# Another order of the side work within a period of a fused attention and expert kernel

**Trace summary.** One profiled execution on the slowest core, in us unless ns is written; L12 is line 12 of the kernel. 1 busy time (PEld: TensorE's weight loads), 2 busy tenths in 40 slices (PEclk: granted clock), 3 DMA queues, 4 the chain that ended last, 5 costly groups with the idle time before them and its releaser, 6 DMA issues.

```text
span 846.3 us, 11786 instructions
## 1 busy us (share of the span) xinstructions
PE 769.6 (91%) x3778; PEld 469.8 (56%) x3778; DVE 498.3 (59%) x1265; ACT 454.8 (54%) x909; POOL 397.5 (47%) x266
## 2 busy tenths in 40 slices
PE   2647899999999999999999999999999999999994
PEld 2433656565565656565655657565565657564542
DVE  6666566566666265765666363566667572666422
ACT  2323365665656356666656463665656563654450
POOL 1020257373645446473736346373636556374552
PEclk9957599999999699999999796999999996999995
DMA  5181532607080623516080803408080714316104
GB/s 147 30 195 22 115 77 46 141 18 173 8 176 14 141 51 76 116 43 142 17 171 12 171 20 77 108 16 175 8 177 15 163 27 109 77 37 145 21 4 106
DMA packets 42041, 71.60 MB, mean 85 GB/s; under 512 B 6747, under 2 KB 27995, under 8 KB 41980
## 3 DMA queue, kind: packets, MB, share of 16 engines
q1 hardware_dynamic: 35324, 66.00, 34.5%
q0 software_dynamic: 6144, 4.72, 3.3%
q10 hardware_dynamic: 512, 0.13, 0.1%
HBM read 14.17 MB, written 5.65 MB: 23 GB/s over the span
## 4 chain that ended last, share of the span: by engine, by line
PE 84%; DVE 8%; ACT 3%; DMA 2%; issue 2%; POOL 0%; ACTq 0%; DVEq 0%; SPq 0%; POOLq 0%
PE AV L464 18%; PE SM L431 12%; PE ST L446 8%; PE ST L447 8%; PE XB L401 7%; PE XB L362 5%; PE XB L363 4%; PE XB L364 4%; PE XB L409 4%; PE XB L473 4%; PE XB L508 3%; ACT KM L700 2%; PE ST L452 2%; PE XB L491 2%; DVE causal_scores L944 1%
## 5 line engine op out<-in xcount | busy, mean ns | idle before, releaser
L1242 POOL TENSOR_TENSOR prob_sums<-prob_sums,probs 128x1024 f32<-128x1024 f32 (+3 forms) x112 | 212.7, 1899 | 156.1 <-ACT probs L754 110.0
L754 ACT ACTIVATE probs<-ST 128x512 f32<-128x512 f32 (+3 forms) x320 | 133.4, 463 | 95.3 <-PE ST L452 59.5
L431 PE MATMUL SM<-KM,QM 96*128 96x512 f32 (+3 forms) x384 | 168.5, 444 | 13.9 <-DVE row_max L944 5.9
L944 DVE CUSTOM_DVE_ANT_0 causal_scores<-SM,causal_of_max 128x128 bf16<-128x128 f32 (+3 forms) x256 | 123.7, 489 | 68.6 <-PE SM L431 64.9
L431 PEld LDWEIGHTS SM<-KM,QM 96*128 96x128 f32 x384 | 72.6, 190 | 126.3 <-issue 44.2
L446 PE MATMUL ST<-cross 128*128 128x512 f32 (+3 forms) x384 | 141.0, 375 | 0.8 <-ACT prob_sums L754 0.6
L464 PE MATMUL AV<-probs,v 128*64 128x512 f32 (+3 forms) x640 | 136.3, 506 | 0.0
L447 PE MATMUL ST<-QM,KM 97*128 97x512 f32 (+3 forms) x384 | 133.9, 356 | 0.0
L947 DVE TENSOR_REDUCE row_max_halves<-SM 128x1 f32<-128x512 f32 x128 | 88.3, 690 | 47.7 <-PE SM L431 47.4
L446 PEld LDWEIGHTS ST<-cross 128*128 128x128 f32 x384 | 75.6, 197 | 33.8 <-issue 22.5
L1228 POOL DMA_INDIRECT residual_and_experts<-expert_rows,slot_token_pair x32 | 53.2, 1663 | 80.5 <-DMA residual_and_experts<-expert_rows,slot_token_pair 78.0
(11 more groups left out here) (138 smaller groups left out, 1255.7 us busy)
## 6 DMA issues: line engine op xcount, KB each, us to landing
cross<-qk_hi SPq DMA_DIRECT2D x64, 256.0 KB
cross<-qk_lo SPq DMA_DIRECT2D x64, 256.0 KB, 6.5
KM<-qk_hi SPq DMA_DIRECT2D x32, 256.0 KB, 4.0
QM<-qk_hi SPq DMA_DIRECT2D x32, 256.0 KB, 4.8
w_gate_up<-in_gup SPq DMA_DIRECT2D x16, 192.0 KB
w_raw<-in_w SPq DMA_DIRECT2D x16, 128.0 KB, 6.2
w_down<-in_dwn SPq DMA_DIRECT2D x16, 96.0 KB
token_table<-attn_out_T SPq DMA_DIRECT2D x1, 1280.0 KB, 5.7
```

Of the source, the lines that this page charges most:

```text
L431: mm(SM[:, g % 2, 0:w], QM[b][0:MROW, a, ib * P:(ib + 1) * P], KM[b][0:MROW, a, j0:j0 + w], start=True, stop=True).then_inc(S["max_scores" ...
L754: fn(probs(s, i)[:, a, :], ST[:, a, 0:w], ACT.Exp).then_inc(S["probs_ready"], 1)
L944: v.tensor_tensor_reduce(biased[:, g % 2, 0:w], SM[:, g % 2, 0:w], causal[:, CH - w:CH], 1.0, NEG, ALU.add, ALU.max, o).then_inc(S["max_ta ...
L1242: g_.tensor_tensor(sums, sums, probs(s, i), ALU.add).then_inc(S["sums_added"], 1)
```

**Starting point.**

| | us |
|---|---|
| median of 3 runs | 857.14 |
| lowest, highest | 848.40, 857.24 |
| profiled execution, its own time | 848.37 |
| span of the profiled execution | 846.3 |

**Task.**

```python
xn = layernorm(x)
q, k, v = rms(xn @ Wq) * qw, rms(xn @ Wk) * kw, xn @ Wv          # 16 heads of 64
gate = softplus(einsum(k, u / |u|) / 8)                          # one per key and head
bias = -max(i - j, 0) * softplus(omega) * slope * gate[j]        # causal, else -inf
attn = softmax(q @ k.T / 8 + bias) @ v @ Wproj
topw, topi = top_k(softmax(xn @ gate_weight.T), 8)               # 32 experts, capacity 128
h = silu(xe @ Wgate.T) * (xe @ Wup.T)                            # xe: the tokens of one expert
out = x + attn + scatter_add(topw * (h @ Wdown.T))
```

**Change tried.** The order of the side work within a period is altered, on all engines alike. The two halves of the value projection go from steps 10 and 11 to steps 3 and 9; the k projection goes from step 0 to step 11 of the period before, and the q projection from step 2 to step 0; the gate goes from step 9 to 8, the gate/up product of the experts from 8 to 6 and their gather transpose from 3 to 2; the late row sums go from step 1, behind the bias rows, to step 2. The other engines' reading out, roundings and weight splits follow. No operation is added or removed.

```diff
--- before.py
+++ after.py
@@ -71,11 +71,11 @@
 
 
 PREP = ["k0", "k1", "q0", "q1", "nk0", "nk1", "nq0", "nq1", "gate"]
-PERIOD = [("k0", 2), ("k1", 2), ("aug0", 1), ("aug1", 1), ("sum1", -1), ("q0", 2), ("q1", 2), ("mx", 0),
-          ("pr0", -1), ("pr1", -1), ("nk0", 2), ("nk1", 2), ("sum0", 0), ("nq0", 2), ("nq1", 2), ("mgu", 0),
-          ("gate", 2), ("mrow", 1), ("meo", 0), ("v0", 1), ("v1", 1)]
+PERIOD = [("q0", 2), ("q1", 2), ("aug0", 1), ("aug1", 1), ("sum1", -1), ("mx", 0), ("v0", 1), ("pr0", -1), ("pr1", -1),
+          ("nk0", 2), ("nk1", 2), ("sum0", 0), ("mgu", 0), ("nq0", 2), ("nq1", 2), ("gate", 2), ("v1", 1), ("mrow", 1),
+          ("meo", 0), ("k0", 3), ("k1", 3)]
 ORDER = [(_n, 0) for _n in PREP + ["aug0", "aug1"]] + [(_n, 1) for _n in PREP[:-1]]
-ORDER += [("mrow", 0), ("v0", 0), ("v1", 0), ("gate", 1)]
+ORDER += [("mrow", 0), ("v0", 0), ("v1", 0), ("gate", 1), ("k0", 2), ("k1", 2)]
 for _s in range(NPAIR):
     ORDER += [(_n, _s + _d) for _n, _d in PERIOD if 0 <= _s + _d < NPAIR]
 ORDER += [("sum1", NPAIR - 1), ("pr0", NPAIR - 1), ("pr1", NPAIR - 1)] + [("ft", _g) for _g in range(4)]
@@ -333,8 +333,8 @@
             for s in range(NPAIR):
                 if s + 1 < NPAIR:
                     spread(s + 1)
+                load_w(s + 3)
                 load_experts(s)
-                load_w(s + 3)
                 load_wv(s + 2)
                 if s >= 1:
                     sp.wait_ge(S["spare_ready"], use("pr1", s - 1)[1])
@@ -475,13 +475,13 @@
 
             def moe_step(s, step):
                 b = s % 2
-                if step == 3:
+                if step == 2:
                     pe.wait_ge(gather_in[b], 32 * (s // 2 + 1))
                     o = spare("mx", s)
                     for e in range(2):
                         last = nc.tensor.transpose(o[:, e * P:(e + 1) * P], G[b][:, e, 0:C], ident)
                     last.then_inc(S["spare_ready"], 1)
-                elif step == 8:
+                elif step == 6:
                     pe.wait_ge(S["xg_ready"], s + 1)
                     pe.wait_ge(S["we_in"], 32 * (s + 1))
                     o = spare("mgu", s)
@@ -562,6 +562,7 @@
             values(0, 0)
             values(0, 1)
             gate(1)
+            project(2, 1)
             pe.wait_ge(S["ones_ready"], 1)
 
             for s in range(NPAIR):
@@ -585,35 +586,35 @@
                     if maxima:
                         max_chunk(s + 1, maxima[-2 if len(maxima) == 4 else 1])
                     if i == 0 and prep:
-                        project(s + 2, 1)
+                        project(s + 2, 0)
                     if i == 1 and nxt:
                         bias_rows(s + 1)
-                    if i == 1 and s > 0:
+                    if i == 2 and s > 0:
                         row_sums(s - 1, 1)
-                    if i == 2 and prep:
-                        project(s + 2, 0)
-                    if i == 3:
+                    if i == 2:
                         moe_step(s, i)
+                    if i == 3 and nxt:
+                        values(s + 1, 0)
                     if i == 4 and s > 0:
                         project_out(s - 1)
                     if i == 5 and prep:
                         head_norm(s + 2, 1)
                     if i == 6:
                         row_sums(s, 0)
+                        moe_step(s, i)
                     if i == 7 and prep:
                         head_norm(s + 2, 0)
-                    if i == 8:
-                        moe_step(s, i)
-                    if i == 9 and prep:
+                    if i == 8 and prep:
                         gate(s + 2)
                     if len(maxima) == 4:
                         max_chunk(s + 1, maxima[3])
                     if i == 9 and nxt:
+                        values(s + 1, 1)
                         max_row(s + 1)
                     if i == 10:
                         moe_step(s, i)
-                    if i >= 10 and nxt:
-                        values(s + 1, i - 10)
+                    if i == 11 and s + 3 < NPAIR:
+                        project(s + 3, 1)
             values_product(NPAIR - 1, NC - 1)
             row_sums(NPAIR - 1, 1)
             project_out(NPAIR - 1)
@@ -656,6 +657,8 @@
             def take_projection(p, t):
 
                 wait(act, S[("lo_q_ready", "lo_k_ready")[t]], p)
+                if t == 1 and p > 0:
+                    act.wait_ge(S["spare_ready"], use("gate", p - 1)[1])
                 for c in range(2):
                     o, free = taken(f"{'qk'[t]}{c}", p)
                     fn(RAW[:, t, c * CH:(c + 1) * CH], o, ACT.Copy).then_inc(S["raw_ready"], 1)
@@ -805,6 +808,9 @@
             max_row(0)
             round_off(1, 0)
             softplus(1)
+            split_values(1)
+            take_projection(2, 1)
+            square(2, 1)
 
             act.wait_ge(S["total_out"], 32)
 
@@ -815,39 +821,36 @@
                         act.wait_ge(S["idx_ready"], 1)
                     exponentials(s, i)
                     if i == 0 and prep:
-                        take_projection(s + 2, 1)
+                        take_projection(s + 2, 0)
                     if i == 1 and nxt:
                         take_bias(s + 1)
-                    if i == 1 and prep:
-                        square(s + 2, 1)
-                    if i == 1 and s > 0:
+                    if i == 2 and s > 0:
                         inverse_sums(s - 1, 1)
-                    if i == 2 and prep:
-                        take_projection(s + 2, 0)
-                    if i == 3:
+                    if i == 2:
                         take_gathered(s)
                     if i == 3 and prep:
                         square(s + 2, 0)
-                    if i == 4 and nxt:
-                        split_values(s + 1)
                     if i == 5 and prep:
                         inverse_rms(s + 2, 1)
                     if i == 6:
                         inverse_sums(s, 0)
-                    if i == 7 and prep:
-                        inverse_rms(s + 2, 0)
+                        silu(s)
                     if i == 7 and prep:
                         round_off(s + 2, 1)
-                    if i == 8:
-                        silu(s)
+                        inverse_rms(s + 2, 0)
+                    if i == 8 and s + 3 < NPAIR:
+                        split_weights(s + 3)
+                    if i == 8 and prep:
+                        round_off(s + 2, 0)
                     if i == 9 and prep:
-                        round_off(s + 2, 0)
+                        softplus(s + 2)
                     if i == 9 and nxt:
                         max_row(s + 1)
                     if i == 10 and prep:
-                        softplus(s + 2)
+                        split_values(s + 2)
                     if i == 11 and s + 3 < NPAIR:
-                        split_weights(s + 3)
+                        take_projection(s + 3, 1)
+                        square(s + 3, 1)
             inverse_sums(NPAIR - 1, 1)
 
 
@@ -1140,32 +1143,33 @@
                         max_chunk(s + 1, g)
                     if i == 1 and nxt:
                         take_bias(s + 1)
-                    if i == 2 and s > 0:
-                        normalise(s - 1, 1)
                     if i == 3 and prep:
                         gate_vector(s + 2)
+                    if i == 3 and s > 0:
+                        normalise(s - 1, 1)
+                    if i == 3 and nxt:
+                        take_values(s + 1, 0)
+                    if i == 7:
+                        expert_hidden(s)
+                        normalise(s, 0)
                     for g in maxima[2:3]:
                         max_chunk(s + 1, g)
                     if i == 4 and s > 0:
                         if s == 1:
                             dve.wait_ge(S["acc_zero"], 1)
                         add_projection(s - 1)
-                    if i == 7:
-                        normalise(s, 0)
                     for g in maxima[3:]:
                         max_chunk(s + 1, g)
                     if i in ADDED and i <= HALF_DONE:
                         add(s, i)
-                    if i == 9:
-                        expert_hidden(s)
                     if i == 9 and prep:
                         take_gate(s + 2)
+                    if i == 9 and nxt:
+                        take_values(s + 1, 1)
+                    if i == 10 and prep:
+                        gate_bias(s + 2)
                     if i == 10:
                         expert_rows(s)
-                    if i == 11 and prep:
-                        gate_bias(s + 2)
-                    if i >= 10 and nxt:
-                        take_values(s + 1, i - 10)
             normalise(NPAIR - 1, 1)
             add_projection(NPAIR - 1)
             dve.wait_ge(S["res_in"], 16)
@@ -1265,12 +1270,12 @@
                         scatter(s - 1, 1)
```

(10 more changed lines are left out.)

**Forecast.** TensorE was taken to set the pace, about 45 us per period at full clock. From 857 us, 25 us of waiting for low weights gave 882; about half taken back for fewer half-speed stretches gave 869, range 840 to 893.

**Effect.** The kernel now needs 5.5% more time.

The changed kernel takes 901.75 us (median of 4 executions, 896.63 to 909.22) against 856.9 before: ratio 1.055, 95% interval 1.045 to 1.065. It is slower by about 45 us. The profiled execution took 896.63 us, its span is 894.5 us.

A forecast was written before the change was run, and what follows sets the result against it.

The forecast's parts named there:

- the largest term: Seam before the k projection at step 11: TensorE waits for GpSimd's low weights, 1.96 us in 13 periods, 25 us.
- the wait for the weights: TensorE at the k projection, step 11, waits for GpSimd's low half of its weights: 1.96 us in 13 periods, 25 us.
- the wait at the row sums does not go: TensorE's wait of about 1 us per period before the row sums (L473) moves to the next maximum product.
- half of the wait comes back from the clock: Before the seam, gate, values and small products no longer crowd; fewer half-speed stretches return about half of 25 us: 882 to 869.

**Why the prediction was wrong.**

The change was expected to be slower, at 869 us with a range to 893, and it took 901.75. The direction and the largest term were right, the size was not.

**The main cause.** TensorE waits twice in front of the k projection that the change put at the end of a period. For the first half it waits for the low part of its weights, which GpSimd computes behind a chain of sums and low halves; for the second half it waits for a PSUM bank that VectorE empties behind the gate bias. In the profiles these are 21.9 and 7.2 us. With the weights split earlier and the bank emptied earlier both waits were gone and TensorE's idle time fell from 117.4 to 89.1 us, 28.3 us, of the 40.7 by which the change had raised it; the median fell from 901.75 to 874.48 us. The ten stretches at half clock that began at these waits were gone with them.

**Right: the wait for the weights.** It was worked out as 1.96 us in 13 periods, 25 us, from the work that left TensorE's path and GpSimd's chain, and measured 1.94 to 1.97 us at ten seams, and 0.8 us at three that a stretch at half clock precedes, 21.9 in all.

**Right: the wait at the row sums does not go.** It was to move to the next product that needs the bias rows. It did: 13.5 us before at the row sums, 17.6 after at the first maximum.

**Missed: the second wait, behind the first.** The prediction asked for one operand of the projection only, its low weights. In the seam shown TensorE waited another 0.55 us for the bank behind the first half, 7.2 us in all. With the weights alone moved ahead this wait became 21.4 us, so the first wait had been hiding most of the second; either fix alone left 13.5 or 21.4 us of waits.

**Missed: VectorE's maxima.** On VectorE the change puts the reading out of the first half of the values and the normalising of the late half in step 3, ahead of the maxima of step 4; TensorE waits 7.6 us for these maxima, 0.4 us before. That the one causes the other was read in the trace; no run took it away.

**The step that failed: half of the wait comes back from the clock.** The prediction added 25 us for the low weights to 857 and took 13 off again, since gate, values and small products would no longer crowd together before the seam. On the whole nothing came back: TensorE's busy time grew by 7.5 us, a miss of some 20 us, and the half clock took 79 us between 110 and 780 us instead of 55. The sum had left out that the new wait brings half clock of its own: ten stretches, 68 us, begin at the idle time of the seam, and none does once the waits are removed. Behind the gate's products the half clock did shrink in this profile, from 55 us to 10; but it was 51 us with both waits removed and 17 us with the projections put back, and the order around the gate is the change's in all three, so that the new order wins this back is not shown.

The rest of the miss, some 18 us, are waits that the sum put at nothing: 7.2 us for the bank, 7.2 more for the maxima, 4.1 more for the moved wait. With the 21.9 us for the weights they make 40.4 us, near the 40.7 us of idle time that the busy times give; with the 7.5 us of busy time that is 48 us, the difference of the two spans, where 12 were predicted.

**What sets the clock stays open in part.** In the six profiles the half clock begins 50 times between 110 and 780 us, at two places only. Fifteen times it begins at one of the seam's waits of 1.9 to 2.5 us, or within 1.7 us behind it. The Trainium skill, in "TensorE: Matmul & The Clock Gate" (Part 1: The HAM clock gate), says that the throttled state is the default and that activity releases it; these 15 stretches agree. The other 35 times, all four of the kernel before among them, no idle time over 0.25 us lies in the 4 us before, but the 16 two-column products of the gate end between 1.6 us before and 0.2 us after the clock falls. No run took these products away, so that they bring the half clock is not shown. Nor do the runs show when it comes: 5 of 20 such waits and 48 of 83 such groups of products have none, and the one program with both waits removed went from a granted clock of 0.931 to 0.900 between executions (853.87 to 879.51 us).

**What may still be slower.** With both waits removed the median was 874.48 us against 856.67 before, but the fastest execution, the one profiled, took 853.87 us, within the range of the kernel before. In that profile the idle time is 12.4 us over that of before (89.1 against 76.7), the waits left are those for the bias rows (17.5 us) and the maxima (7.5 us), and the busy time is 6.9 us less (762.7 against 769.6). The other three executions have a lower granted clock and no profile. So a cost in waits is shown, and a cost in time is not beyond the spread of the clock. This was not tried further.

**What to carry to other kernels.**

When a step is moved ahead in the program, list every operand and buffer that it needs, with the engine and the program position that releases each one: the second-latest release becomes the wait as soon as the latest is mended. A fix is best judged by the idle time and by the list of waits before the total: here the weights split earlier gained 24 us, as if they had been the whole cause, while the waits at the seam only fell from 29.1 to 21.4 us and most of the gain was clock. Do not credit a reordering with a better clock unless a run shows it: one program went from 853.87 to 879.51 us as its granted clock went from 0.931 to 0.900. And look up what stands in front of each stretch at half clock, for it need not be the wait that one has in mind: here 35 of 50 begin behind the gate's small products.

**What the runs showed of the hardware.**

VectorE's small operations lengthened beside GpSimd. In the changed kernel an operation of the gate bias on 128 x 16 elements, L880, takes 0.13 us at least and 2.36 us in the median. Of the instructions of L880, L883, L890, L891 and L894 from 110 us on, 63 took over 0.35 us, and all 63 end within 0.05 us of the end of a GpSimd instruction. The Trainium skill, in "SBUF — State Buffer" (Who interferes with whom), says that VectorE operations with two SBUF inputs, and copies, casts and scalar operations in some modes, share a port pair with GpSimd, and that the later one blocks until the other is done; the trace agrees. With both waits removed, where they run behind the expert rows, L880 takes 0.29 us in the median. No run took GpSimd's work away to prove it.

The half clock is not a fixed charge on a program. Total times at half clock between 110 and 780 us were 55 us before, 79 after the change, 43 with the weights early, 41 with the expert rows first, 51 with both moves and 17 with the projections put back, for nearly the same matmuls (3072 to 3282 fall between these times).
